# A mixture of experts with two running sums: the even experts keep to the second sum to the end

## The chip, the cores and the metric

The kernel runs on one core of a Trainium2 chip. The metric is the device time of one execution in microseconds, as the median of several. The profile comes from one execution of its own, and times inside it are counted from its first instruction.

## The reference

For 4 batches of 512 tokens with 512 channels: a scan over time in both directions gives `flat`, a router picks 4 of 32 experts for each of the 2048 tokens, every expert works on at most 256 rows, and a shared network works on all of them.

```
flat   = bi_wkv(x, side, side, w, u, cond)            # 2048 x 512
idx, g = top 4 of 32 experts (in 4 of 8 groups), weights g
xe[e]  = the first 256 rows of flat that chose e
ye[e]  = relu(xe[e] @ up[e].T)**2 @ down[e].T
routed = sum over the 4 choices of g * ye
shared = relu(flat @ shared_up.T)**2 @ shared_down.T
out    = x + routed + shared
```

## The kernel before

All arithmetic is float32; each weight and activation is split into a high and a low float32r part, and a product is three matmuls (`three`, L358 to L362). The first part of the kernel (up to the first y at 312.2 us) does the scans, the router and most of the shared network; it also writes `x` to `out`, zeros to a second sum in HBM, `half_sum` (2048 rows of 512, as `out`), and the shared network's rows of batches 0 to 2 onto `out`. The change doesn't touch it.

The second part is a loop over the 32 experts. Each engine runs its own program, and semaphores order them. For expert e:

- SP loads the expert's weights into one of four slots of `work` (`raw`, L338 to L346) and its rows, four experts ahead.
- TensorE turns the rows (`turn_expert`), then `expert_up(e)`, then `expert_down(e - 1)` into two banks, one for each half of 128 rows.
- ScalarE and VectorE split weights and rows, square the hidden layer, and ScalarE scales each half into `yb`, a buffer of four halves: two for even and two for odd experts (`results`, L733, the activation at L743). It waits there until the scatters of expert e - 2 have landed, since they read the same halves.
- GpSimd issues two indirect DMAs (L1198), one per half, that add the 128 rows of `yb` to the rows of `out` or `half_sum` that the tokens name (`add_result`, L1181). Several experts can name the same row, so two scatters into one sum must not be in flight together; the two sums let an even and an odd expert be in flight at once. `s_sc[0]` counts the landed scatters of even experts and `s_sc[1]` those of odd ones, 32 for each expert.

The experts 0 to 27 alternate between `half_sum` (even) and `out` (odd). The last four (`SERIAL = 4`) all go to `out`, and each waits for the landing of the one before it.

Behind expert 26, the last on `half_sum`, SP loads it into `work` in four quarters, one per batch, each into the slot of an expert that is through with its weights (L349 to L353). The last batch's shared rows are still in four banks of PSUM: TensorE makes two of them ahead of the expert loop and the other two behind it (`last_down`, L445, called at L565; it waits for ScalarE to have read the bank, L450). VectorE adds the four banks to the last quarter (L1122), which needs the quarter's load. Last, GpSimd waits for all scatters (L1205) and merges: three DMAs add quarters 0 to 2 to `out` (L1208), each behind its load (`s_half[b]`), and two add the halves of quarter 3 (L1213), each behind two of VectorE's adds (`s_last`). The kernel ends when they have landed.

Of the kernel before, what the change touches and what calls it, by code (L numbers as in the profile page):

```python
# [18 lines left out]
E, G, TKG, K, H = 32, 8, 4, 4, 256  # L19
# [13 lines left out]
ZREP = 5  # L33
NZ = E * CAP * ROW // (P * ZW * ZREP)
ZHALF = 2
SERIAL = 4
EXP_KLIM = 10686474581524.463
RAW = 4

# [1 line left out]
def adaln_moe_kernel(nc, xT, kT, xrow, cond, wdec, ubon, gateT, bias, upT, downT, supT, sdownT, out):  # L41
    rows = nc.dram_tensor("slot_rows", [E * CAP, ROW], FP, kind="Internal").ap()
    half_sum = nc.dram_tensor("half_sum", [NTOK, C], FP, kind="Internal").ap()

    ctx = ExitStack()
    with ctx:
# [3 lines left out]
        def sem(name):  # L50
            return ctx.enter_context(nc.semaphore(name))
# [139 lines left out]
        s_sc = [sem("s_scattered0"), sem("s_scattered1")]  # L191
# [34 lines left out]
        def row_use(b, i):  # L226

            return uses(b) + i + (2 if b == 0 else 0)
# [25 lines left out]
        def half_of(b):  # L254

            return raw[:, b, :].rearrange("p (i c) -> p i c", i=NI)
# [5 lines left out]
        def wait_low(eng, q):  # L262

            eng.wait_ge(s_swl, q + 1)

        def staging(q):

            place_ = fT[:, 1, :, :] if q in (2, 3) else yb
            return place_[:, 2 * (q % 2):2 * (q % 2) + 2, :].rearrange("p a c -> p (a c)")
# [18 lines left out]
        @block.sync  # L288
        def _(sp):
            def load_tile(n):  # L290
                b, c = divmod(n, NC)
                if n >= 3:
                    sp.wait_ge(s_dv, n - 2)
                sp.dma_start(kt[n % 3], kT[c * P:(c + 1) * P, b, :]).then_inc(s_k[n % 3], 16)
                if n >= 3:
                    sp.wait_ge(s_flat, n - 2)
                sp.dma_start(er[n % 3], xT[c * P:(c + 1) * P, b, :]).then_inc(s_r[n % 3], 16)

            def load_stage(q):
                if q >= 4:  # L300
                    wait_low(sp, q - 4 if q < 6 else q - 2)
                src = supT[:, q, :] if q < NC else sdownT[:, 2 * (q - NC):2 * (q - NC) + 2, :].rearrange("p j c -> p (j c)")
                sp.dma_start(staging(q), src).then_inc(s_stage[q % 4], 16)

            sp.dma_start(rowt[:, 0, 0, 0:C], cond.rearrange("b t -> (b t)").partition_broadcast(P)).then_inc(s_cond, 16)
            sp.dma_start(kt[0], kT[0:P, 0, :]).then_inc(s_k[0], 16)
            sp.dma_start(wcol[:, :], wdec).then_inc(s_wdec, 16)
            sp.dma_start(ucol[:, :], ubon).then_inc(s_ubon, 16)
            sp.dma_start(er[0], xT[0:P, 0, :]).then_inc(s_r[0], 16)
            load_tile(1)  # L310
            for q in range(4):
                load_stage(q)
            load_tile(2)
            for s in range(B + 1):
                for c in range(NC):
                    n = NC * s + c + 3
                    for q in LOAD_AT.get(n - 3, ()):
                        load_stage(q)
                    if n < NT:
                        load_tile(n)  # L320
                    if n < NC - 1 + B:
                        b = n - NC + 1
                        sp.dma_start(out[b * T:(b + 1) * T, :].rearrange("(p j) c -> p (j c)", p=P),
                                     xrow[b * T:(b + 1) * T, :].rearrange("(p j) c -> p (j c)", p=P)).then_inc(s_base, 16)
                if s == B - 1:
                    sp.wait_ge(s_flat, NT)
                    for e in range(RAW):
                        sp.dma_start(raw[:, e, 0:UPW], upT[e]).then_inc(s_raw[e], 16)
                        sp.dma_start(raw[:, e, UPW:UPW + DNW], downT[e]).then_inc(s_raw[e], 16)

            sp.wait_ge(s_flo, NT)
            sp.wait_ge(s_full, row_use(B - 1, NI - 1) + 1)
            for x in (0, 1):
                sp.wait_ge(s_sent[x], 16 * NI * K * B // 2)
            for e in range(RAW):
                sp.dma_start(xe[:, e, :, :].bitcast(FP), rows[e * CAP:(e + 1) * CAP, :].rearrange("(p h) r -> p h r", h=NS)).then_inc(s_xg[e], 16)

            with sp.Fori(1, E // RAW) as i:  # L338
                for u in range(RAW):
                    sp.wait_ge(s_upl, i * RAW + (u - RAW + 1))  # L340
                    sp.dma_start(raw[:, u, 0:UPW], upT[bass.ds(i * RAW + u, 1)].rearrange("o p n -> (o p) n")).then_inc(s_raw[u], 16)
                    sp.wait_ge(s_tr, 2 * (i * RAW + (u - RAW + 1)))
                    sp.wait_ge(s_wx, i * RAW + (u - RAW + 1))
                    sp.dma_start(xe[:, u, :, :].bitcast(FP), rows[bass.ds((i * RAW + u) * CAP, CAP), :].rearrange("(p h) r -> p h r", h=NS)).then_inc(s_xg[u], 16)
                    sp.wait_ge(s_dnl, i * RAW + (u - RAW + 1))
                    sp.dma_start(raw[:, u, UPW:UPW + DNW], downT[bass.ds(i * RAW + u, 1)].rearrange("o p n -> (o p) n")).then_inc(s_raw[u], 16)  # L346


            sp.wait_ge(s_sc[0], 32 * (E - SERIAL) // 2)  # L349
            for b in range(B):  # L350
                sp.wait_ge(s_upl, E - RAW + b + 1)
                sp.wait_ge(s_dnl, E - RAW + b + 1)
                sp.dma_start(half_of(b), half_sum[b * T:(b + 1) * T, :].rearrange("(i p) c -> p i c", p=P)).then_inc(s_half[b], 16)  # L353
# [772 lines left out]
        def _(pl):  # L1126
# [54 lines left out]
            def add_result(e):  # L1181

                x = e % 2
                if e == 0:
                    pl.wait_ge(s_zhalf, 16 * ZHALF)
                elif e == 1:
                    for i in range(NI):
                        pl.wait_ge(s_added[i], 16 * (B - 1))
                elif e >= E - SERIAL:
                    pl.wait_ge(s_sc[1 - x], 32 * ((e + 1) // 2))  # L1190
                else:
                    pl.wait_ge(s_sc[x], 32 * (e // 2))
                dst = half_sum if x == 0 and e < E - SERIAL else out
                pl.wait_ge(s_wx, e + 1)
                for h in range(NS):
                    pl.wait_ge(s_y, 2 * e + h + 1)
                    pl.sem_inc(s_go, 1)
                    pl.indirect_dma_start(dst[:, :], bass.IndirectOffsetOnAxis(ap=token[:, e % RAW, h:h + 1], axis=0),  # L1198
                                          yb[:, 2 * x + h, :], None, compute_op=ALU.add,
                                          bounds_check=NTOK - 1, oob_is_err=False).then_inc(s_sc[x], 16)  # L1200

            for e in range(E):
                add_result(e)
# [46 lines left out]
```

## Time and profile before

| what | value |
|---|---|
| median of 3 runs | 557.49 us (556.32 to 557.68) |
| the profiled execution | 556.21 us |
| its span, first to last instruction | 554.5 us |
| TensorE (matmuls) busy | 427.8 us, 77% |
| VectorE busy | 396.1 us, 71% |
| ScalarE busy | 345.6 us, 62% |
| GpSimd busy | 213.6 us, 39% |
| mean granted clock of TensorE | 0.926 |
| moved by DMA | 113.58 MB, mean 205 GB/s |

The busy times are sums over the whole span and say nothing of a stage. The DMA share is the mean busy share of the core's 16 DMA engines; it is worked out from the packets' own times and goes above 1 where packets overlap. SPq and POOLq are DMA issues; an issue's duration is not that of its transfer.

### The profile page before, as it was taken

The page shows a single profiled execution, that of the slowest core. Times are in us where ns is not written, and L with a number is a line of the kernel's source. Part 1 is how long each engine was busy: PE and PEld are TensorE (multiplying, and loading weights), DVE is VectorE, ACT ScalarE, POOL GpSimd, SP SyncE. Part 2 cuts the span into 40 slices and gives each one's busy share as a digit, 9 for nine tenths or more (in the row PEclk, how much of TensorE's full clock was granted, in tenths as well). Part 3 has the DMA queues.
Part 4 walks back from the last instruction along what each step waited for, and adds up shares of the span by engine and source line. Part 5 has one row for each costly group of instructions (what it writes and reads, how often), then busy time and mean ns, then how long its engine had stood idle before and what let it go on. Part 6 is the DMA issues. An engine that isn't in the chain of part 4 may idle for free. (4 is left out here: it accounts for less than half of the span.)

```text
span 554.5 us, 7867 instructions
## 1 busy us (share of the span) xinstructions
PE 427.8 (77%) x2365; PEld 356.3 (64%) x2365; DVE 396.1 (71%) x742; ACT 345.6 (62%) x524; POOL 213.6 (39%) x161
## 2 busy tenths in 40 slices
PE   0034692787879796989987999999999999996600
PEld 0023572564667575867865999999999999995500
DVE  5999789998899969995622776777767777772000
ACT  5655573764667574653732788888888888882000
POOL 1000000038500872037572256565565655543330
PEclk9997796987989899999988999999999999998955
DMA  7899873567821225008505897879997768775596
GB/s 246 332 337 387 336 277 154 216 249 234 258 57 43 75 72 76 2 4 313 97 16 212 277 303 273 254 273 265 276 309 257 267 240 260 211 238 118 73 176 127
DMA packets 46411, 113.58 MB, mean 205 GB/s; under 512 B 13653, under 2 KB 13781, under 8 KB 46320
## 3 DMA queue, kind: packets, MB, share of 16 engines
q1 hardware_dynamic: 22256, 73.15, 37.9%
q0 software_dynamic: 18192, 17.48, 18.0%
q10 hardware_dynamic: 5936, 22.63, 10.3%
q8 instruction: 12, 0.20, 0.1%
q14 instruction: 15, 0.12, 0.1%
HBM read 73.22 MB, written 69.21 MB: 257 GB/s over the span
## 5 line engine op out<-in xcount | busy, mean ns | idle before, releaser
L1170 POOL DMA_INDIRECT slot_rows<-token_rows,slot_of_choice x64 | 76.4, 1194 | 86.0 <-issue 53.5
L1198 POOL DMA_INDIRECT out_rows<-y,slot_token x36 | 64.7, 1798 | 57.8 <-ACT y L743 34.4
L1198 POOL DMA_INDIRECT half_sum<-y,slot_token x28 | 51.7, 1847 | 52.2 <-ACT y L743 47.9
L1074 DVE TENSOR_TENSOR parts<-work,parts 128x1024 fp32r<-128x1024 f32 x32 | 39.2, 1225 | 44.6 <-ACT parts L704 44.4
L743 ACT ACTIVATE y<-bank,slot_weight 128x512 f32<-128x512 f32 x64 | 44.0, 689 | 29.4 <-PE bank L362 22.8
L360 PE MATMUL bank<-shared_down,h_hi 128*128 128x512 f32 x96 | 42.6, 444 | 21.2 <-DVE h_lo L919 19.5
L360 PE MATMUL bank<-parts,shared_up 128*128 128x512 f32 x128 | 52.9, 413 | 3.6 <-ACT token_rows L685 2.2
L361 PE MATMUL bank<-parts,shared_up 128*128 128x512 f32 x128 | 51.6, 403 | 0.0
L362 PE MATMUL bank<-parts,shared_up 128*128 128x512 f32 x128 | 51.3, 401 | 0.0
L360 PE MATMUL bank<-parts,h_hi 128*128 128x512 f32 x128 | 50.3, 393 | 0.0
L361 PE MATMUL bank<-parts,h_hi 128*128 128x512 f32 x128 | 50.2, 392 | 0.0
L362 PE MATMUL bank<-parts,h_lo 128*128 128x512 f32 x128 | 49.9, 390 | 0.0
L1161 POOL IOTA token_rows<- 128x64 int32 x4 | 4.8, 1211 | 108.4 <-DMA slot_rows<-zeros 108.4
L360 PE MATMUL bank<-parts,gate_hi 128*32 128x512 f32 x16 | 8.1, 508 | 48.1 <-DVE parts L910 48.1
L362 PE MATMUL bank<-shared_down,h_lo 128*128 128x512 f32 x96 | 40.3, 420 | 0.0
L361 PE MATMUL bank<-shared_down,h_hi 128*128 128x512 f32 x96 | 40.2, 419 | 0.0
L1079 DVE TENSOR_TENSOR parts<-work,parts 128x1024 fp32r<-128x1024 f32 x32 | 39.0, 1218 | 1.5 <-ACT parts L709 1.5
L360 PEld LDWEIGHTS bank<-shared_down,h_hi 128*128 128x128 f32 x96 | 19.7, 205 | 30.3 <-DVE h_lo L919 24.0
L874 DVE TENSOR_TENSOR_SCAN work<-decay,work 128x512 f32<-128x512 f32 x32 | 39.0, 1219 | 0.0
L871 DVE TENSOR_TENSOR_SCAN work<-decay,work 128x512 f32<-128x512 f32 x32 | 38.9, 1217 | 0.0
L360 PE MATMUL bank<-xt,parts 128*128 128x256 f32 x128 | 37.7, 294 | 0.0
L360 PE MATMUL bank<-xt_odd,parts 128*128 128x256 f32 x128 | 37.2, 291 | 0.0
(167 smaller groups left out, 1265.1 us busy)
## 6 DMA issues: line engine op xcount, KB each, us to landing
slot_rows<-zeros ACTq DMA_DIRECT2D x7, 2560.0 KB, 12.9
slot_rows_in<-slot_rows SPq DMA_DIRECT2D x32, 560.0 KB, 5.8
work<-upT SPq DMA_DIRECT2D x32, 512.0 KB
work<-downT SPq DMA_DIRECT2D x32, 512.0 KB
work<-kT SPq DMA_DIRECT2D x16, 256.0 KB, 4.6
work<-xT SPq DMA_DIRECT2D x16, 256.0 KB, 3.7
half_sum<-zeros ACTq DMA_DIRECT2D x2, 2048.0 KB, 7.9
work<-half_sum SPq DMA_DIRECT2D x4, 1024.0 KB, 6.2
```

What stands on the lines that cost most here:

```text
L360: pe.matmul(dst, lhs[0], rhs[0], start=first, stop=False)
L361: pe.matmul(dst, lhs[0], rhs[1], start=False, stop=False)
L362: return pe.matmul(dst, lhs[1], rhs[0], start=False, stop=last)
L743: act.activation(yb[:, 2 * (u % 2) + h, :], ybank[h][:, :], ACT.Copy, scale=wx[:, u, h:h + 1]).then_inc(s_y, 1)
L871: return dve.tensor_tensor_scan(dst, decay(n), src, 0.0, ALU.mult, ALU.add)
L874: return link(dve.tensor_tensor_scan(x[:, ::-1], decay(n), x[:, ::-1], 0.0, ALU.mult, ALU.add))
L1074: dve.tensor_tensor(parts[u % 2][:, 1, 0:UPW], raw[:, u, 0:UPW], parts[u % 2][:, 0, 0:UPW].bitcast(FP), ALU.subtract).then_inc(s_upl, 1)
L1079: dve.tensor_tensor(parts[u % 2][:, 1, UPW:UPW + DNW], raw[:, u, UPW:UPW + DNW], parts[u % 2][:, 0, UPW:UPW + DNW].bitcast(FP), ALU.subtra ...
L1161: pl.iota(rowt[:, x, :, C + E:ROW].bitcast(I32), pattern=[[P, NI], [0, ROW - C - E]], base=b * T, channel_multiplier=1).then_inc(s_numbere ...
L1170: pl.indirect_dma_start(rows[:, :], bass.IndirectOffsetOnAxis(ap=place_of[:, b, i * K + k:i * K + k + 1], axis=0), rowt[:, x, i, :], None, ...
L1198: pl.indirect_dma_start(dst[:, :], bass.IndirectOffsetOnAxis(ap=token[:, e % RAW, h:h + 1], axis=0), yb[:, 2 * x + h, :], None, compute_op ...
```

## The change

Experts 28 to 31 are treated as the others are: even ones add into `half_sum`, odd ones into `out`, and each waits for the expert two before it. SP waits for all even experts, 30 included, before it loads the first quarter.

```diff
-SERIAL = 4
...
-            sp.wait_ge(s_sc[0], 32 * (E - SERIAL) // 2)
+            sp.wait_ge(s_sc[0], 32 * E // 2)
             for b in range(B):
                 sp.wait_ge(s_upl, E - RAW + b + 1)
                 sp.wait_ge(s_dnl, E - RAW + b + 1)
...
                 elif e == 1:
                     for i in range(NI):
                         pl.wait_ge(s_added[i], 16 * (B - 1))
-                elif e >= E - SERIAL:
-                    pl.wait_ge(s_sc[1 - x], 32 * ((e + 1) // 2))
                 else:
                     pl.wait_ge(s_sc[x], 32 * (e // 2))
-                dst = half_sum if x == 0 and e < E - SERIAL else out
+                dst = (half_sum, out)[x]
```

## Rows read from the trace of the kernel before

**Rows 1.** The chain that ended last, in order of time: start us, us, what.

```profile
519.99 1.55 DMA out_rows<-y,slot_token
...
525.81 3.98 POOL out_rows L1208 x3
529.78 2.43 POOL out_rows L1213 x2
```

**Rows 2.** Busy time by stretch; last three columns: granted TensorE clock, DMA share, GB/s.

```profile
488.50:489.50 1.00, 1.00 (x6) 0.84 (x5) 1.00 (x3) 0.53 (x1) 0.00 (x0) 1.00 1.09 418
490.00:491.00 1.00, 1.00 (x12) 0.87 (x10) 0.60 (x1) 0.70 (x2) 0.00 (x0) 1.00 1.03 167
...
502.00:504.00 2.00, 2.00 (x10) 1.50 (x9) 0.15 (x1) 0.69 (x1) 1.70 (x2) 1.00 1.06 398
504.00:505.00 1.00, 1.00 (x6) 0.68 (x4) 0.00 (x0) 0.00 (x0) 0.37 (x1) 1.00 1.04 246
...
520.00:524.70 4.70, 2.29 (x11) 1.55 (x9) 0.69 (x1) 0.00 (x0) 1.54 (x1) 1.00 0.88 111
...
535.00:540.00 5.00, 0.00 (x0) 0.00 (x0) 0.00 (x0) 0.00 (x0) 0.00 (x0) 0.50 1.13 206
...
549.00:549.50 0.50, 0.00 (x0) 0.00 (x0) 0.00 (x0) 0.00 (x0) 0.00 (x0) 0.50 0.39 66
549.50:554.50 5.00, 0.00 (x0) 0.00 (x0) 0.00 (x0) 0.00 (x0) 0.00 (x0) 0.50 0.00 0
```

**Rows 3.** DMA issues: engine, count, KB each, median us from issue to landing.

```profile
work<-half_sum SPq DMA_DIRECT2D x4, 1024.0 KB, 6.2
...
out_rows<-work POOLq DMA_DIRECT2D x3, 1024.0 KB, 13.6
...
out_rows<-work POOLq DMA_DIRECT2D x2, 512.0 KB, 20.1
```

**Rows 4.** GpSimd in order of time: start us, us, instruction, idle before and releaser.

```profile
478.19 1.54 POOL L1198 DMA_INDIRECT half_sum<-y,slot_token  x1 [2.35 <-ACT y L743]
...
484.54 1.54 POOL L1198 DMA_INDIRECT out_rows<-y,slot_token  x1 [2.36 <-ACT y L743]
...
493.68 2.29 POOL L1198 DMA_INDIRECT out_rows<-y,slot_token  x1 [5.19 <-DMA out_rows<-y,slot_token]
...
500.97 1.54 POOL L1198 DMA_INDIRECT out_rows<-y,slot_token  x1 [3.15 <-DMA out_rows<-y,slot_token]
...
510.26 1.54 POOL L1198 DMA_INDIRECT out_rows<-y,slot_token  x1 [5.90 <-ACT y L743]
...
518.14 1.55 POOL L1198 DMA_INDIRECT out_rows<-y,slot_token  x1 [4.48 <-DMA out_rows<-y,slot_token]
```

**Rows 5.** ScalarE's y, in order of time, of experts 26, 29, 30 and 31.

```profile
476.56 0.69 ACT L743 ACTIVATE y<-bank,slot_weight 128x512 f32<-128x512 f32 x1 [0.18 <-PE bank L362]
...
495.55 0.69 ACT L743 ACTIVATE y<-bank,slot_weight 128x512 f32<-128x512 f32 x1 [0.20 <-PE bank L362]
...
501.17 0.69 ACT L743 ACTIVATE y<-bank,slot_weight 128x512 f32<-128x512 f32 x1 [0.20 <-PE bank L362]
...
508.73 1.26 ACT L743 ACTIVATE y<-bank,slot_weight 128x512 f32<-128x512 f32 x2 [5.59 <-DMA out_rows<-y,slot_token]
```

**Rows 6.** TensorE in order of time, around the end of expert 31.

```profile
502.24 0.46 PE L360 MATMUL bank<-parts,h_hi 128*128 128x512 f32 x1
...
503.47 0.39 PE L362 MATMUL bank<-parts,h_lo 128*128 128x512 f32 x1
...
509.56 0.54 PE L360 MATMUL bank<-shared_down,shared_up 128*128 128x512 f32 x1 [4.34 <-ACT y L743]
```

**Rows 7.** SP's issues of the loads: all four merged, then the last alone.

```profile
485.16 14.99 SPq L353 DMA_DIRECT2D work<-half_sum  x4
...
499.79 0.36 SPq L353 DMA_DIRECT2D work<-half_sum  x1
```

**Rows 8.** Line 353, the loads of the quarters: issue to landing.

```profile
DMA to landing us min/median/max: 5.1/6.2/7.0
```

**Rows 9.** VectorE's adds into the last quarter, one of four.

```profile
516.88 0.69 DVE L1122 TENSOR_TENSOR work<-bank,work 128x512 f32<-128x512 f32 x1 [10.20 <-PE bank L362]
```

## The prediction

> **What bounds the kernel now.** I read the chain of waits first. It names only the last stretch: the last scatter of expert 31 at 519.99, then a wait, then the merges of the second sum (`half_sum`) into `out` from 525.81 to 532.2 [rows 1]. An issue is not a landing, so the stretches of time come next. Once the merges flow, the DMA engines carry only the merges, at a share of 1.13 and 206 GB/s, until a last remnant behind 549.0 (66 GB/s in half a microsecond, so it ends at about 549.2), and no engine computes [rows 2]. Four quarters are 4096 KB, 4.19 MB [rows 3], and at 206 GB/s they are 20.4 us. So the end is bound by the DMA engines from the first byte of the first merge (549.2 less 20.4 is 528.8, 3.0 us after the issue at 525.81), and then 5.3 us of nothing follow, to 554.5 [rows 2].
>
> Why do the merges start only at 525.8? GpSimd's instructions in order of time show it. Up to expert 27 a pair of scatters comes every 6.3 us, for expert 26 1.63 us after ScalarE starts its first y (476.56 to 478.19) [rows 4, 5]. From expert 28 on each pair stands behind the landing of the pair before: 493.68, 500.97, 510.26, 518.14 [rows 4]. ScalarE's last y shows the same delay: TensorE issued expert 31's down blocks from 502.24 on, but the last two y are computed from 508.73 on, released by a scatter that landed, 5.59 us late [rows 5, 6]. So GpSimd's 5.90 us of waiting ahead of 510.26, laid on ScalarE, are a scatter's too [rows 4]. The loads of the quarters are meanwhile hidden: four issues by SP from 485.16 to 499.79, each landed 5.1 to 7.0 us later, 6.2 in the median [rows 7, 8].
>
> **The change, part by part.**
>
> *Removed: the serial order of experts 28 to 31.* Each pair now waits for the pair two before it, as experts 2 to 27 do. The y of expert 30 starts at 501.17, and nothing ahead of it on ScalarE was late [rows 5]. So its scatters go at 501.17 + 1.63 = 502.8, and not at 510.26. Its second one starts 1.85 later (518.14 to 519.99), at 504.65, takes 1.55 and ends at 506.2 [rows 1, 4]. Expert 31: TensorE's first half of down ends about 503.9 (six matmuls, the sixth issued at 503.47 [rows 6]), and expert 29 (y at 495.55, so scatters at 497.2) has landed by 497.2 + 5.8 to 7.6 = 503.0 to 504.8. So the y of expert 31 is not late any more, and GpSimd itself is next. The pair goes 0.3 us behind 506.2 (the gap within a pair) or a little more; I take 506.8 against 518.14, which is 11.3 us earlier. TensorE's stall of 4.34 us ahead of 509.56 [rows 6] should go too. It is worth nothing: the two last sums of the shared part, 48 matmuls, at 0.25 us from one to the next (502.24 to 503.47 is five steps), end 12 us after 505.2, by about 517, before anything needs them.
>
> *How long a scatter pair takes to land.* Expert 28's took 5.8 us (493.68 to 500.97, less the 1.53 by which GpSimd's record at 510.26 lies behind ScalarE's at 508.73 for the same landing). Expert 27's, beside a load, took 7.6 us the same way (484.54 to 493.68, less 1.53). Expert 26's, from its first issue to the SP load that waits for it, took 6.97 (478.19 to 485.16), SP's own reaction in it [rows 4, 5, 7]. I take 6.97 for expert 30, as it is the very wait in question, with 6.1 and 7.9 as bounds (5.8 and 7.6 with 0.3 for SP, an estimate: 6.97 less the mean of the two).
>
> *Moved: the four loads.* They stood behind expert 26 and the weight blocks' release. They now stand behind expert 30: first issue at 502.8 + 6.97 = 509.8 (508.9 to 510.7). This takes back most of what the first part gives. SP has nothing else to issue, and nothing is queued behind them. The first bytes come 2.2 us after an issue (499.79 to 502.0), at 512.0. A load alone moves 398 GB/s (502 to 504) or 418 (488.5 to 489.5) [rows 2, 7]. 4.19 MB at 400 are 10.5 us of full DMA engines, work that was hidden under the experts and now lies in the open.
>
> A rule can be weighed here. The Trainium skill (DMA: Bandwidth & Descriptors, Specifications) gives about 358 GB/s as the limit of one core's HBM. By it the loads would last 11.7 us and the gain be 1.2 us less; the 398 and 418 GB/s of this trace are above it, and the trace decides.
>
> *Left of expert 31's scatters.* Before, their bytes flowed from 520.0 to 524.7, 1.9 us after the issue and for 4.7 us, at a DMA share of 0.88 [rows 2]. Now that is 508.7 to 513.4; behind 512.0 1.4 us are left, which the loads must share.
>
> *When the first merge can go.* It needs expert 31 landed and quarter 0 landed. Quarter 0: 509.8 + 6.2 (median of the four) = 516.0. The scatters: 513.4, some 1.4 later for the sharing, 514.8. The first merge is issued 1.1 us after a landing (524.7 to 525.81), at 517.1, and its bytes start 3.0 us later, at 520.1, and not at 528.8. The merges themselves stay as they are: three of 1024 KB and two of 512 KB.
>
> *The sum.* Between 512.0 and 520.1 the engines have the scatter's rest (1.4) and 6.7 us of loads; 3.8 us of loads are left when the merges begin, so I see no moment without work. A mixed second is neither cheap nor dear in the rows: at 504 to 505 a load's end and a scatter share the engines at a share of 1.04 and 246 GB/s, between the 400 of a load and the 206 of a merge [rows 2]. So the works add up: 512.0 + 1.4 + 10.5 + 20.4 = 544.3 against 549.2, a gain of 4.9 us. The 5.3 us behind the last byte stay. The bounds of the landing (508.9 to 510.7) move it by 0.9 either way; 10.0 or 11.0 us of loads (418 and 380 GB/s) by 0.5; together a gain of about 3.5 to 6.3.
>
> The profiled execution took 556.21 us (span 554.5 and 1.7 around it), so 551.3 for its like. It lies low among the runs shown: their median is 557.49, they go from 556.32 to 557.68. The mean of all four is 556.9; I put the forecast on that, less 4.9 and with a little towards the median: **552.3**.
>
> **The rivals.**
>
> *No overlap, so no change.* If the four loads share the queue so that they land together, or the merges wait in effect for all, the first merge goes at 512.0 + 1.4 + 10.5 + 1.1 = 525.0, 0.8 us before today's 525.81: about 556.4, no measurable change. For it: all four are issued within a few us and nothing bars them from mixing. Against it: they stand in one queue, in order, and each of before was landed within 7.0 us. Chance 0.12.
>
> *Slower: loads crawl beside adding transfers.* Place: the loads from 512 on. Between 490 and 491, a load beside a scatter, the engines moved 167 GB/s at a share of 1.03 [rows 2]; at that rate all four take 25.1 us and not 10.5, the end comes 14.6 - 4.9 = 9.7 us later than now, about 566.6. The point from which it decides: loads of 10.5 + 4.9 = 15.4 us, 272 GB/s. For it: the row. Against it: it lasted a microsecond, a scatter has hundreds of single rows, and most of the loading is done before the first merge's bytes. A middle case gives some 561. Chance 0.11.
>
> *The last quarter comes late.* The last two merges need quarter 3 and VectorE's four adds (0.69 each [rows 9]). If loads and merges take turns row by row, a merged row costs about twice a loaded one (206 against 400 GB/s), so the last 3.8 us of loads take three times as long, to 531.5; two adds, the issue and 3.0 us give first bytes at about 536. The three merges ahead need the engines until 520.1 + 3.8 + 15.3 = 539.2, so 3 us are to spare. With those gone, each further microsecond is lost; at 2.5 lost the gain is 2.4, time 554.8. Chance 0.07. The Trainium skill (DMA: Bandwidth & Descriptors, SWDGE vs HWDGE vs iDMA) says that an engine serves its queues in turn; no row here shows the turns themselves.
>
> *Cheap overlap.* If the merges run at their full 206 GB/s from 520.1 whatever the loads do, the last byte is at 540.5, a gain of 8.7, about 548.4. Against it: the share of 1.13 in the merges leaves no idle engine. Chance 0.08.
>
> **How the numbers follow.** The forecast's own case has 0.62, with 550.4 to 554.4. The range of 8 in 10 takes in the late quarter and most of the case without overlap above, and part of cheap overlap below: 549.0 to 556.9. A measurement of this kernel tells about 0.3% (1.7 us) from no change. Faster: 0.62 + 0.08 + 0.07 = 0.77; same: 0.12; slower: 0.11.
>
> **What the changed profile would show.** Scatter pairs of experts 28 to 31 some 6 us apart, the last at about 506.8, with no wait on a landing ahead of ScalarE's last y; no stall of TensorE ahead of the last shared blocks, which end by 517. Four SP loads together at 509.8, behind a long wait on a scatter to `half_sum`. The first merge at 517.1 and released by quarter 0 (were it at 525, the first rival holds). GB/s near 400 from 512 to 520, then a mix, then 206 to the end at 544.3. VectorE's four adds all behind quarter 3, between 524 and 535. The prediction is wrong if the loads take over 15.4 us of engine time, if the engines run dry between quarter 2's merge and quarter 3's, or if expert 30's scatters don't go at 502.8.

## The result and the profile after

The changed kernel is a little faster: 553.94 us median of 20 runs against 555.61 us for the kernel before beside them, a ratio of 0.9965 with a 95% interval of 0.9954 to 0.9976, or 1.3 to 2.6 us. A second set gave 0.9964 (0.9949 to 0.9979). The forecast was a gain of 4.9 us, to 552.3 us.

GpSimd in order of time shows the serial order gone (start us, us, instruction, idle before and releaser):

```profile
491.34 1.55 POOL L1195 DMA_INDIRECT half_sum<-y,slot_token  x1 [2.67 <-ACT y L742]
...
497.38 1.54 POOL L1195 DMA_INDIRECT out_rows<-y,slot_token  x1 [2.36 <-ACT y L742]
...
503.71 1.54 POOL L1195 DMA_INDIRECT half_sum<-y,slot_token  x1 [2.39 <-ACT y L742]
...
507.42 1.55 POOL L1195 DMA_INDIRECT out_rows<-y,slot_token  x1 [0.30 <-issue]
...
518.81 1.35 POOL L1205 DMA_DIRECT2D out_rows<-work  x1 [7.99 <-DMA work<-half_sum]
521.22 1.29 POOL L1205 DMA_DIRECT2D out_rows<-work  x1 [1.06 <-DMA work<-half_sum]
523.94 1.28 POOL L1205 DMA_DIRECT2D out_rows<-work  x1 [1.43 <-DMA work<-half_sum]
532.29 2.40 POOL L1210 DMA_DIRECT2D out_rows<-work  x2 [7.07 <-DVE work L1121]
```

Experts 29 to 31 go at 497.38, 503.71 and 507.42, where before they went at 500.97, 510.26 and 518.14 [rows 4]. The first merge goes at 518.81 and not at 525.81 [rows 1], and it is released by a load. The two merges of quarter 3 come much later, at 532.29, behind VectorE. ScalarE's y of experts 30 and 31 (the last one waits 1.22 us, not 5.59 [rows 5]):

```profile
501.35 0.69 ACT L742 ACTIVATE y<-bank,slot_weight 128x512 f32<-128x512 f32 x1 [0.20 <-PE bank L361]
...
504.53 0.69 ACT L742 ACTIVATE y<-bank,slot_weight 128x512 f32<-128x512 f32 x1 [1.22 <-DMA out_rows<-y,slot_token]
```

SP's four loads are issued together, no more spread from 485.16 [rows 7], and take up to 18.8 us to land, not 7.0 [rows 8]:

```profile
510.29 4.17 SPq L352 DMA_DIRECT2D work<-half_sum  x4
```

```profile
DMA to landing us min/median/max: 7.9/11.2/18.8
```

The stretches (last columns: granted clock, DMA share, GB/s) answer to [rows 2]:

```profile
512.00:512.50 0.50, 0.50 (x3) 0.40 (x3) 0.00 (x0) 0.00 (x0) 0.00 (x0) 1.00 1.34 66
512.50:513.00 0.50, 0.50 (x4) 0.40 (x3) 0.00 (x0) 0.00 (x0) 0.00 (x0) 1.00 0.30 41
513.00:515.50 2.50, 2.50 (x13) 2.07 (x12) 0.00 (x0) 0.00 (x0) 0.00 (x0) 1.00 0.99 255
516.00:523.00 7.00, 0.53 (x3) 0.10 (x1) 0.00 (x0) 0.00 (x0) 2.64 (x2) 0.89 1.06 399
524.50:527.50 3.00, 0.00 (x0) 0.00 (x0) 0.00 (x0) 0.00 (x0) 0.72 (x1) 0.50 1.09 254
529.00:545.00 16.00, 0.00 (x0) 0.00 (x0) 2.48 (x4) 0.00 (x0) 2.40 (x2) 0.50 1.13 207
545.00:546.00 1.00, 0.00 (x0) 0.00 (x0) 0.00 (x0) 0.00 (x0) 0.00 (x0) 0.50 0.59 105
546.00:546.50 0.50, 0.00 (x0) 0.00 (x0) 0.00 (x0) 0.00 (x0) 0.00 (x0) 0.50 0.07 12
546.50:551.40 4.90, 0.00 (x0) 0.00 (x0) 0.00 (x0) 0.00 (x0) 0.00 (x0) 0.50 0.00 0
```

The loads' first packets come at 511.8, but the microsecond from 512 moves next to nothing (66 and 41 GB/s in its halves). From 513 to 515.5 the loads share the engines with the rest of expert 31's scatters, at 255 GB/s for both together. Then loads alone run at 399 GB/s, loads and merges together at 254, and merges alone at 207, without a gap. The full flow ends at about 545.65 (the microsecond from 545 has half of the full rate; before it ended at 549.2 [rows 2]), and single packets go on to 546.5 (before to 549.6).

Who moved what in the two mixed stretches, 513 to 515.5 and then 524.5 to 527.5 (queue, packets, MB, share of the 16 engines; q0 carries the scatters and merges that GpSimd issues, q1 the loads that SP issues):

```profile
q0 software_dynamic: 128, 0.24, 51.5%
q1 hardware_dynamic: 196, 0.40, 47.5%
```

```profile
q0 software_dynamic: 194, 0.40, 71.6%
q1 hardware_dynamic: 182, 0.36, 37.0%
```

The chain of waits now runs through expert 30's scatters, the last of the four loads and the last merges (start us, us, what):

```profile
503.71 1.54 POOL half_sum L1195
505.56 4.72 DMA half_sum<-y,slot_token
511.89 18.79 DMA work<-half_sum
532.29 2.40 POOL out_rows L1210 x2
```

The median times from issue to landing say the same as the chain: the loads 11.2 us and not 6.2, the last merges 12.7 and not 20.1 [rows 3], since they are issued late into a shorter queue.

```profile
work<-half_sum SPq DMA_DIRECT2D x4, 1024.0 KB, 11.2
...
out_rows<-work POOLq DMA_DIRECT2D x3, 1024.0 KB, 15.7
...
out_rows<-work POOLq DMA_DIRECT2D x2, 512.0 KB, 12.7
```

**How to compare traces here.** The profiled executions reach the expert loop at different times. Expert 26's first scatter starts at 478.19 in the first profile of before, and between 478.26 and 479.91 in the others. What comes ahead of it is the same code. So I give for each trace the end of its last data packet, counted from that scatter: 71.4 us before (71.2 in a second profile of the same kernel), 68.1 in the changed one (68.6 in a second). By that the gain is 3.2 and 2.6 us in the two pairs of profiles, against 1.3 to 2.6 in the timed runs; the spans of the two pairs differ by 3.1 (554.5, 551.4) and 1.6 us (554.8, 553.2). The first pair flatters the change: its execution of before (556.21) lies 0.6 above the median of its kernel beside it, its changed one (553.15) 0.8 below. The timed ratio is what counts for the size.

### The profile page after: what moved, and what is told of

Same layout as the page of the kernel before. It is cut to its first block, busy times and chain, and to the rows that moved or that the text cites. A ratio compares the mean times of both kernels' runs of the same rounds, so it can differ in the third digit from the quotient of the medians.

```text
span 551.4 us, 7867 instructions
## 1 busy us (share of the span) xinstructions
PE 425.2 (77%) x2365; PEld 355.8 (65%) x2365; DVE 396.4 (72%) x742; ACT 345.7 (63%) x524; POOL 213.5 (39%) x161
## 4 chain that ended last, share of the span: by engine, by line
PE 44%; DVE 27%; DMA 9%; issue 9%; ACT 4%; POOL 3%; SPq 1%; DVEq 0%; POOLq 0%; ACTq 0%
PE bank L359 13%; PE bank L360 13%; PE bank L361 13%; DVE work L873 5%; DMA work<-kT 4%; PE bank L482 4%; DMA work<-half_sum 3%; DVE work L870 2%; DVE h_lo L918 2%; POOL slot_rows L1169 2%; DVE work L894 2%; DVE work L886 2%; DVE work L877 2%; DVE work L822 1%; DVE parts L909 1%
## 5 line engine op out<-in xcount | busy, mean ns | idle before, releaser
L1195 POOL DMA_INDIRECT half_sum<-y,slot_token x32 | 58.2, 1819 | 58.7 <-ACT y L742 54.0
L1195 POOL DMA_INDIRECT out_rows<-y,slot_token x32 | 58.3, 1823 | 41.1 <-ACT y L742 30.9
## 6 DMA issues: line engine op xcount, KB each, us to landing
work<-upT SPq DMA_DIRECT2D x32, 512.0 KB
work<-downT SPq DMA_DIRECT2D x32, 512.0 KB
work<-half_sum SPq DMA_DIRECT2D x4, 1024.0 KB, 11.2
```

## The experiments

| kernel | ratio to before | 95% interval | last packet behind expert 26's first scatter, us |
|---|---|---|---|
| before, again | 1.0007 | 0.9993 to 1.0020 | 71.2 |
| changed, again | 0.9964 | 0.9949 to 0.9979 | 68.6 |
| order alone | 0.9843 | 0.9825 to 0.9860 | 62.9 |
| loads alone | 1.0015 | 0.9999 to 1.0030 | 72.5 |
| SERIAL = 2 | 1.0007 | 0.9995 to 1.0019 | 71.8 |
| first merge behind all loads | 1.0038 | 1.0020 to 1.0057 | 73.9 |
| loads behind expert 31 | 0.9993 | 0.9973 to 1.0012 | 70.7 |
| direct merges | 0.9866 | 0.9845 to 0.9888 | 62.0 |
| direct, 8 KB pieces | 0.9849 | 0.9823 to 0.9875 | 62.1 |
| direct, load last | 0.9848 | 0.9825 to 0.9872 | 62.9 |
| SERIAL = 2, direct | 0.9996 | 0.9980 to 1.0012 | 70.4 |
| SERIAL = 2, direct, load last | 0.9969 | 0.9953 to 0.9986 | 69.6 |

**The two kernels again.** Of the changed one:

> The changed kernel once more, for a second profile and more times. Theory (the works of the DMA engines add up, a gain of 3 to 3.5 us in the trace): ratio 0.994 to 0.9975, last transferred byte about 3.5 us earlier than in the kernel before, first loads issued at about 510, last quarter landed only at about 530. Rival (the gain seen in the one trace is chance of that execution): the last byte is within 1.5 us of the 549.2 of before.

The last two merges were issued at 533.89, so quarter 3 was late here too, and the last packet came 68.6 us behind the scatter: the gain is there again, and not chance. But the first load was issued at 512.41, not at about 510 as expected. The same wait, from expert 30's first scatter to SP's first load, can be read in five profiles, since what differs between their kernels acts only behind it: 6.58 us in the first trace, 7.40 here (505.01 to 512.41), 8.53 and 8.58 in two of the direct forms below (504.31 to 512.84; 503.90 to 512.48) and 8.21 in the one with the first merge behind all loads (505.00 to 513.21). SP's rows here and in the direct form:

```profile
512.41 4.10 SPq L352 DMA_DIRECT2D work<-half_sum  x4
```

```profile
512.84 0.40 SPq L352 DMA_DIRECT2D work<-half_sum  x1
```

Of the kernel before:

> The kernel before once more, for a second profile. Theory: last byte at about 549, as in the first profile, ratio 1.000. Rival (the first profile was an execution above its median): last byte 0.6 us or more earlier, so that the trace's difference to the changed kernel is nearer to the 1.9 us of the timed runs.

Its last packet came at 549.9 against 549.6, or 71.2 and 71.4 us behind the scatter. So the stretch that the change touches was not unusually long in the first profile, and the rival falls.

**The serial order alone taken away.** What experts 28 and 30 add goes to a third sum that nothing merges, so the result lacks it; the traffic is the same.

```diff
+    third = nc.dram_tensor("third_sum", [NTOK, C], FP, kind="Internal").ap()
...
-            sp.wait_ge(s_sc[0], 32 * E // 2)
+            sp.wait_ge(s_sc[0], 32 * (E - 4) // 2)
...
-                dst = (half_sum, out)[x]
+                dst = out if x else (half_sum if e < E - 4 else third)
```

> Leaves out of the result what experts 28 and 30 add: they scatter to a third sum that is never merged. So the serial order is gone, but half_sum is complete behind expert 26 and its loads stay hidden under the experts as before. Theory (serial order and loads are two costs, and the loads take back most): expert 31's scatters go at about 507 and land at about 513, the first merge is issued at about 514.5 and not at 525.8, last byte at about 538, gain 11 us, ratio 0.980. Rival (the merges or something else bound the end, the serial order was never worth 11 us): gain of 5 us or less.

It gave 1.57%, 8.7 us (8.5 in the trace), not 11. The order was worth most of what was said, and the change keeps under a quarter of it by the timed runs; the next kernels show what took the rest. The 2 to 3 us that are missing show on GpSimd and ScalarE (scatters of experts 29 and 31 and the first merge, then the y of expert 31):

```profile
498.76 1.54 POOL L1196 DMA_INDIRECT out_rows<-y,slot_token  x1 [2.36 <-ACT y L743]
...
511.19 1.54 POOL L1196 DMA_INDIRECT out_rows<-y,slot_token  x1 [2.69 <-ACT y L743]
...
518.93 3.98 POOL L1206 DMA_DIRECT2D out_rows<-work  x3 [4.34 <-issue]
```

```profile
509.55 1.27 ACT L743 ACTIVATE y<-bank,slot_weight 128x512 f32<-128x512 f32 x2 [4.84 <-DMA out_rows<-y,slot_token]
```

Expert 29's pair, issued at 498.76, releases ScalarE only at 509.55, 10.8 us later. In the changed kernel, with no load beside it, the same took 7.15 us (497.38 to 504.53). Expert 30's pair followed in both; only here quarter 3's load ran beside it. That the load does it is shown further down.

**The loads alone moved.**

```diff
-            sp.wait_ge(s_sc[0], 32 * (E - SERIAL) // 2)
+            sp.wait_ge(s_sc[0], 32 * E // 2)
```

> The kernel before with only SP's wait changed: the loads of the second sum stand behind expert 30, the serial order stays. Theory (loads cost 10.5 us of DMA time in the open, partly filling the wait for expert 31): expert 30 lands at 516.6, loads from about 519 on beside expert 31's scatters, first merge at about 527, last byte at 519.3 + 10.5 + 4.1 + 20.4 = 554.3, 5 us later than before, ratio 1.009. Rival (transfers beside each other cost little): last byte at most 1.5 us later.

The last packet is 1.1 us later and the runs 0.15% slower (interval -0.01 to 0.30%), not 5 us. The reason is on GpSimd (experts 30 and 31, first merge):

```profile
508.52 1.55 POOL L1198 DMA_INDIRECT out_rows<-y,slot_token  x1 [5.29 <-ACT y L743]
...
516.48 1.54 POOL L1198 DMA_INDIRECT out_rows<-y,slot_token  x1 [4.55 <-DMA out_rows<-y,slot_token]
...
528.12 3.97 POOL L1208 DMA_DIRECT2D out_rows<-work  x3 [8.24 <-DMA out_rows<-y,slot_token]
```

Counted from expert 26's first scatter (479.91 here), expert 31 goes at 36.6 us, against 39.95 before (518.14 less 478.19): with no load beside them the serial scatters run 3.4 us faster. So the loads in the open cost about 4.5, of which the chain gives back 3.4.

**A shorter serial tail.**

```diff
-SERIAL = 4
+SERIAL = 2
```

> The kernel before with SERIAL = 2: only experts 30 and 31 go to out in a row, expert 28 is the last on half_sum. Theory: expert 28 has landed at about 498, the loads are still nearly hidden behind the experts (from 498.5 to 510); expert 30's scatters at about 505.5, expert 31's at about 513, landed 519, first merge issued at about 520.5, last byte at about 544, gain 5 us, ratio 0.991, faster than the changed kernel. Rival (loads beside scatters delay the chain of 29, 30 and 31 as much as is won): gain 2 us or less.

No gain at all, so the rival holds. All four loads are issued from 497.52, beside expert 29's pair. The stretches of it, and ScalarE's last y:

```profile
500.00:501.00 1.00, 1.00 (x10) 1.00 (x10) 0.98 (x1) 0.00 (x0) 0.69 (x2) 1.00 1.06 410
501.00:509.00 8.00, 5.73 (x26) 4.28 (x24) 1.36 (x3) 2.61 (x4) 1.67 (x1) 1.00 1.00 283
509.00:513.00 4.00, 2.33 (x6) 1.88 (x7) 0.00 (x0) 1.26 (x2) 1.54 (x1) 0.52 1.06 404
```

```profile
509.83 1.26 ACT L743 ACTIVATE y<-bank,slot_weight 128x512 f32<-128x512 f32 x2 [5.17 <-DMA out_rows<-y,slot_token]
```

Expert 29's pair, issued at 498.72, holds ScalarE to 509.83, 11.1 us. The loads alone ran at 410 and 404 GB/s, the stretch with both at 283. What came late was the pair's first packet: at 504.2, 5.5 us behind its issue, where it is 2.1 with no load beside it (497.38 to 499.48 in the changed kernel). From 500 to 504 only SP's queue moved data, 1.31 MB:

```profile
q1 hardware_dynamic: 657, 1.31, 95.2%
```

It is the same for expert 31's pair in the kernel with the loads alone moved: 516.48 to 522.3, 5.8 us.

**Only one load beside expert 29, or none.** SERIAL = 2 with direct merges (below), and then with quarter 3's load behind expert 31:

```diff
-            sp.wait_ge(s_sc[0], 32 * (E - SERIAL) // 2)
+            sp.wait_ge(s_sc[1], 32 * E // 2)
```

> SERIAL = 2 and the merges of quarters 0 to 2 straight out of HBM: quarter 3's load is hidden, and nothing but the scatters stands ahead of the merges. Theory: expert 29's, 30's and 31's chain is not held up by loads, expert 31 landed at about 518.5, last byte at 542.5; slower than the direct form with two sums to the end (538). Rival (the direct merges are slow): later than SERIAL = 2 with loads.

> SERIAL = 2 with direct merges, and the one load that is left (quarter 3) held back until expert 31 has landed; before, it ran beside expert 29's scatters. Theory (a load delays scatters that run beside it, by more than its own 2.6 us): expert 29's pair lands about 7 us after its issue and not 10.5, so expert 30's goes 3 to 3.5 us earlier, all behind it too, ratio 0.994 against 0.9996 of the form with the load beside expert 29. Rival (expert 29's pair was late for another reason): expert 30's goes as late as before.

The last y of both, the load beside expert 29 first:

```profile
507.94 1.27 ACT L743 ACTIVATE y<-bank,slot_weight 128x512 f32<-128x512 f32 x2 [4.63 <-DMA out_rows<-y,slot_token]
```

```profile
506.37 1.27 ACT L743 ACTIVATE y<-bank,slot_weight 128x512 f32<-128x512 f32 x2 [1.52 <-DMA out_rows<-y,slot_token]
```

With one load of 1 MB beside it, expert 29's pair took 10.6 us (497.38 to 507.94); with none 7.5 (498.90 to 506.37). A load of 1 MB, 2.6 us at 400 GB/s, thus delayed the pair by 3.1 us. From 502.0 to 504.6 none of the pair's data moved, only the load's:

```profile
q1 hardware_dynamic: 276, 0.57, 80.4%
```

The kernels differ by less, 0.27% (0.9996 and 0.9969; the intervals overlap from 0.9980 to 0.9986) and under 1 us in the last packet, since the load held back then runs beside the merges; the expectation of 0.994 left that out. The first merge is 2.7 us earlier (43.8 us behind expert 26's first scatter, not 46.5). The expectation for the first of the two was 6 us too early, half of it for this reason; the other half I can't place.

**The first merge behind all four loads.**

```diff
             for b in range(B - 1):
+                pl.wait_ge(s_half[B - 1], 16)
                 pl.wait_ge(s_half[b], 16)
```

> The changed kernel, with the first merge waiting for all four loads. Theory (overlap only hides the gap between a landing and the first merged byte, as the works add up): loads done at about 524 to 525, merges' bytes from about 528 to 529, last byte at about 549, 3 us later than in the changed kernel, so about as the kernel before. Rival (mixing loads and merges is dear): no later than the changed kernel, or earlier. Rival (mixing is cheap): 5 us later or more.

It is slower than the changed kernel by 0.74% (4.1 us; 5 to 6 in the trace, of which some 1 is expert 30's later landing, 8.21 us, and not the edit), and so slower than before. The stretches show loads alone, the hole, merges alone:

```profile
521.00:526.00 5.00, 0.00 (x0) 0.00 (x0) 0.00 (x0) 0.00 (x0) 0.00 (x0) 0.69 1.05 398
527.00:532.00 5.00, 0.00 (x0) 0.00 (x0) 2.48 (x4) 0.00 (x0) 2.48 (x4) 0.50 0.26 19
534.00:552.00 18.00, 0.00 (x0) 0.00 (x0) 0.00 (x0) 0.00 (x0) 1.92 (x2) 0.50 1.13 207
```

The mixing saves the hole of some 5 us between the last load and the first merged bytes, more than the 3 that I gave. Mixing itself is neither dear nor free.

**The loads behind expert 31 too.**

```diff
             sp.wait_ge(s_sc[0], 32 * E // 2)
+            sp.wait_ge(s_sc[1], 32 * E // 2)
```

> The changed kernel, with the loads behind expert 31's landing too, not only behind expert 30's. Theory (the engines' works add up, and the loads beside expert 31's pair fill time that it leaves): expert 31 lands at about 514 (some 0.5 us earlier), first load's bytes at about 516.5 and at 400 GB/s at once, last byte at 516.5 + 10.5 + 20.4 = 547.4, 1.5 us later than in the changed kernel; ratio about 0.999. Rival (what the loads move beside the scatters is worth nothing): last byte as in the changed kernel, ratio 0.9965.

0.9993 against 0.9964, 1.6 us slower, as expected (the intervals overlap from 0.9973 to 0.9979); a hole in the traffic, then the loads, whose first microseconds are slower than 400 GB/s, then the mix:

```profile
512.00:516.00 4.00, 4.00 (x19) 3.33 (x18) 0.00 (x0) 0.00 (x0) 0.00 (x0) 1.00 0.52 69
517.00:526.00 9.00, 0.00 (x0) 0.00 (x0) 0.00 (x0) 0.00 (x0) 2.64 (x2) 0.74 1.02 370
528.00:531.00 3.00, 0.00 (x0) 0.00 (x0) 0.00 (x0) 0.00 (x0) 0.00 (x0) 0.50 1.11 247
```

**Merges straight out of HBM.**

```diff
-            for b in range(B):
+            for b in (B - 1,):
                 sp.wait_ge(s_upl, E - RAW + b + 1)
...
             for b in range(B - 1):
-                pl.wait_ge(s_half[b], 16)
-                pl.dma_start(out[b * T:(b + 1) * T, :].rearrange("(i p) c -> p i c", p=P), half_of(b),
+                pl.dma_start(out[b * T:(b + 1) * T, :].rearrange("(i p) c -> p i c", p=P),
+                             half_sum[b * T:(b + 1) * T, :].rearrange("(i p) c -> p i c", p=P),
```

> The changed kernel, but quarters 0 to 2 are not loaded: their merges read half_sum in HBM and add to out from there; only quarter 3 is loaded. Same rows of 2 KB. Theory (the loads' 10.5 us of DMA time are the cost of the change, and a merge costs the engines the same from HBM as from SBUF): first merge issued at about 515.5, engines' work from 512 on 2 + 2.6 + 20.4, last byte at about 538, 8 us before the changed kernel, ratio to before 0.979. Rival (a merge out of HBM is slower, since all of its traffic is HBM's): merges flow at well under 206 GB/s; at 150 the three quarters take 21 us and not 15.3, and most of the gain over the changed kernel is gone.

This is 1.34% faster than before and some 1% (5.4 us) faster than the changed kernel; expected were 2.1% and 8 us. The stretches (quarter 3's load with the end of the scatters; the start of the merges; merges):

```profile
515.00:518.00 3.00, 2.34 (x11) 1.60 (x9) 0.00 (x0) 0.00 (x0) 1.56 (x2) 1.00 0.92 310
518.00:520.00 2.00, 0.00 (x0) 0.00 (x0) 0.00 (x0) 0.00 (x0) 2.00 (x2) 1.00 0.70 99
520.00:535.00 15.00, 0.00 (x0) 0.00 (x0) 2.48 (x4) 0.00 (x0) 2.78 (x3) 0.56 1.12 205
```

A merge from HBM runs at the same 205 GB/s as one from SBUF. The last packet came some 2 us later than expected: expert 30's and 31's scatters landed late (first merge at 516.44, not 515.5), and the engines are not full at 518 to 520, as nothing is left to hide the first merge's start. Two variants, with pieces of 8 KB and with the last load behind expert 31:

```diff
-                pl.dma_start(out[b * T:(b + 1) * T, :].rearrange("(i p) c -> p i c", p=P),
-                             half_sum[b * T:(b + 1) * T, :].rearrange("(i p) c -> p i c", p=P),
-                             accum_op=ALU.add).then_inc(s_whole, 16)
+                pl.dma_start(out[b * T:(b + 1) * T, :].rearrange("(p i) c -> p (i c)", i=NI),
+                             half_sum[b * T:(b + 1) * T, :].rearrange("(p i) c -> p (i c)", i=NI),
+                             accum_op=ALU.add, max_dma_last_dim=8192).then_inc(s_whole, 16)
```

> As the direct form (quarters 0 to 2 merged straight out of HBM, sums kept apart to the end), but with pieces of 8 KB and not 2 KB. Theory (the merges are bound by the bytes that they read and write): the same 206 GB/s, last byte within 1 us of the direct form, ratio about 0.986. Rival (2 KB pieces cost the engines something each): 230 GB/s or more for the three quarters, last byte 2 us or more earlier, ratio 0.983 or less.

> The direct form with two sums to the end, and quarter 3's load held back until expert 31 has landed, so that it runs beside the merges. Theory: expert 31's pair lands up to 1 us earlier, as no load runs beside it, but the load's 2.6 us move behind the landing; last byte 0 to 2 us later than in the direct form, ratio 0.986 to 0.99. Rival (the load delays the pair by more than it takes): earlier, ratio 0.984 or less.

Neither can be told from the direct form; the three intervals overlap. With 8 KB pieces the rate was 212 GB/s, with a dip to 159:

```profile
520.00:531.00 11.00, 0.00 (x0) 0.00 (x0) 2.20 (x4) 0.00 (x0) 2.43 (x2) 0.57 1.04 212
531.00:534.00 3.00, 0.00 (x0) 0.00 (x0) 0.00 (x0) 0.00 (x0) 0.00 (x0) 0.50 0.96 159
```

So the merges are bound by bytes, not by the number of pieces. Moving the last load changed nothing that the runs can tell (expected was a ratio of 0.986 to 0.990): the first merge went at 516.42, against 516.44. That says little of a load beside scatters, for in the direct form the load's data flowed from 514 on and expert 31's ended at 515.5, so they met for little more than a microsecond.

## Why the prediction held in direction and was too large

**Removed serial order: right.** Expert 31's pair was forecast at 506.8 against 518.14 and went at 507.42. Expert 30's was forecast at 502.8 and went at 503.71, 0.7 us late when the 0.18 us by which this execution is late is taken off (478.37 against 478.19): I took the 1.63 us from y to scatter as fixed, and here it was 2.36 (501.35 to 503.71), as in the other profiles. The scatter started 2.39 us behind the end of the pair before; what holds it there is open. TensorE's stall went and was worth nothing, as said.

**Landing and first load: right in this trace, too short in most.** Expert 30's landing took 6.58 us (forecast 6.97), and the first load went at 510.29 (forecast 509.8). But in the four other profiles it took 7.40 to 8.58, three times above the bound of 7.9. The rows that the bounds came from were poor models. Expert 28's pair, the 5.8 us, moved almost nothing: all of its 288 packets together hold 2 KB, where the pairs of experts 29 to 31 move 512 KB each; expert 27's moved 138 KB. And none of them had the next pair issued 3.7 us behind it, as expert 30's now has.

**The sum: the term for the shared stretch was too small.** From 512.0 to the merges' own 20.4 us I had 1.4 us for the rest of expert 31's scatters and 10.5 for the loads, 11.9. The trace has, to the end of the full flow at 545.65, 13.25, or 13.1 with the 0.18 us taken off, so 1.2 more. Some 0.9 of it is the microsecond from 512, which I had taken as full and which moved 0.05 MB. The rest is the stretch from 513 to 515.5: 0.24 MB of scatters and 0.40 MB of loads would need 2.2 us at 206 and 400 GB/s, and took 2.5. Another 0.5 is the tail: single packets run 0.9 us behind the full flow, where before they ran 0.4. So the trace gives 3.2 us of gain where the sum gave 4.9, and the timed runs 1.3 to 2.6. **What is left** between the traces (3.2 and 2.6) and the timed runs is about a microsecond on average and not explained; that the landing of expert 30 was at its shortest in the first trace fits it, but two profiles of a kernel don't settle a microsecond.

**The time was nearer than the gain, and that is luck.** The forecast of 552.3 stood on 557.2 for the kernel before, which measured 555.61 beside the changed one, 1.6 less. The gain was 3.2 too large (4.9 and 1.7). The two errors offset each other, and so 553.94 lies within the 550.4 to 554.4 of the forecast's own case, though the timed gain lies outside that case's 3.5 to 6.3 us.

**That the loads take back most: right,** and shown by a kernel for each half: the order alone gives 8.7 us, the loads behind expert 31 as well leave 0.4 of it (interval -0.7 to 1.5), the change itself keeps 2. What I had not seen is that the loads were not hidden before. They cost the serial scatters 3.4 us there. It is the main reason why each half alone missed its expectation (8.7 and not 11; 0.8 slower and not 5).

**The rivals.** *No overlap* is out: the first merge went at 518.81 with loads under way, and the kernel that forces it lost 0.74%. *Slower* is out, and its row was misread: in that microsecond of 167 GB/s, 195 of the 234 packets were of expert 27's scatters and held 0.10 MB, half a KB each on average. Beside expert 31's full rows the two together moved 255 GB/s for 2.5 us, and the loads then 399. *The last quarter comes late* happened, at no price: it landed at 530.7 (511.89 and 18.8), where plain order gave 524 and the turns 531.5; its merges were issued at 532.3 while quarter 2's still filled the engines at 207 GB/s. If loads (400) and merges (206) take turns piece by piece, the mix runs at 2 / (1/400 + 1/206) = 272 GB/s, and 254 was measured, with 194 packets of the merges against 182 of the loads: nearly one for one. The Trainium skill (DMA: Bandwidth & Descriptors, SWDGE vs HWDGE vs iDMA) says that an engine serves its queues in turn. For loads beside merges the trace agrees by these packets; from 502.0 to 504.6 in the kernel with one load beside expert 29 no turn of the scatters is seen. *Cheap overlap* is out: in the mix the merges moved 0.40 MB in 3 us, 133 GB/s and not 206.

The Trainium skill (DMA: Bandwidth & Descriptors, Specifications) gives about 358 GB/s as the limit of one core's HBM. The loads ran at 399 for 7 us with nothing else beside them, so for this kernel, with one core at work, the measurement decides again.

## What to carry to other kernels

When a wait is taken out of the end of a kernel, ask what it hid: here 4 MB of loads stood under the serial chain. In the open, their time adds to that of the 4 MB of merges, so a chain worth 8.7 us gave 2. The better cure was not to schedule the loads but to do without them: a merge from HBM to HBM ran at the same rate as one from SBUF here, and that form is 1.3 to 1.5% faster than the kernel before. A transfer that looks hidden can still be paid for by whatever waits for another transfer beside it. And before the landing of one transfer is taken from another like it, look at how many bytes each moved.

## What the runs showed of the hardware

- Adding DMAs of whole quarters run at 205 to 207 GB/s with all engines full, from SBUF or from HBM, in pieces of 2 KB; with 8 KB pieces 212 with a dip to 159. Plain loads, once in full flow, run at 398 to 418 (370 over 9 us with their start).
- A pair of adding scatters (256 rows of 2 KB, expert 29's) holds its waiter 7.2 to 7.5 us from its issue when alone; 10.6 us beside one 1 MB load; 11.1 beside the run of all four. An almost empty pair (2 KB in all, expert 28's) still took 5.8.
- Most of that delay stands ahead of the first packet: 5.5 and 5.8 us behind the issue with loads in full flow, 2.1 without. For an adding DMA of a quarter it is 4.6 to 4.7 us (518.81 to 523.55 in the changed kernel) against 1.9 (525.81 to 527.7 before). What in the queues makes it so, no run here shows.
